# Graph attention: where VectorE loads the two registers of a visit

### Which function is being tuned?

```python
Wh = (h @ W.T).reshape(N, H, D)
attn = (jnp.concatenate([Wh[src], Wh[dst]], axis=-1) * a[None]).sum(-1)
attn = jax.nn.leaky_relu(attn, negative_slope=0.2) + edge_feat @ W_e.T
max_v = jax.ops.segment_max(attn, dst, num_segments=N)
exp_v = jnp.exp(attn - max_v[dst])
denom = jax.ops.segment_sum(exp_v, dst, num_segments=N)
alpha = exp_v / (denom[dst] + 1e-09)
agg = jax.ops.segment_sum(alpha[..., None] * Wh[src], dst, num_segments=N)
```

### What does the change do?

The load of a visit's pair leaves the top of the turn. `foresee` loads the pair of the next visit into two further registers, between the seventh `highest` and the addition of line 1192; `taken` moves them at the top of the next turn into the registers of its slot. The first visit does its own `foresee`. `pairs` gets two more columns, set to zero, since the last visit loads one pair past the end. The other engines go on loading as before.

```diff
+    def foresee(self, eng, i):
+        if (eng, "next") not in self.regs:
+            self.regs[eng, "next"] = [eng.alloc_register(f"pair{k}_{self.nc.next_id()}") for k in range(2)]
+        eng.load(self.regs[eng, "next"], self.pairs[0:1, ds(i * 2, 2)])
+
+    def taken(self, eng, slot):
...
+        for to, since in zip(self.regs[eng, slot], self.regs[eng, "next"]):
+            eng.reg_mov(to, since)
         return self.held(eng, slot)
...
                     if now:
                         i, r, v = now
-                        tile, _ = vis.pair(dve, i, r)
+                        if isinstance(i, int) and i == 0:
+                            vis.foresee(dve, i)
+                        tile, _ = vis.taken(dve, r)
 
                         ev["zmm"].wait(dve, v - R)
                         ev["hot_"].wait(dve, v - R)
                         ev["far_"].wait(dve, v - 1)
                         v_.tensor_scalar(rel[:, r % 2], ...)            # line 1120
...
                     highest(6)
                     if now:
+                        vis.foresee(dve, now[0] + 1)
                         ev["z2_"].wait(dve, v1)
                         v_.tensor_tensor(attn[:, r1], z2[:], efw[:, ds(tile * H, GH)], ALU.add)...   # line 1192
                     highest(7)
```

More of the change, by code:

```diff
@@ L176, in build @@
         meta = psb("meta", [1, 64], I32)
-        pairs = psb("pairs", [1, 2 * PG], I32)
+        pairs = psb("pairs", [1, 2 * PG + 2], I32)
         baseB = psb("baseB", [P, PG])
-        phase_visits(nc, dst, ident, iota, dstf, identf, iotaf, epsc, meta, sums, aux,
+        phase_visits(nc, dst, ident, iota, dstf, identf, iotaf, epsc, meta, pairs, sums, aux,
                      visit_base, visit_pair)
@@ L192, in build, with phase_visits @@
         phase_last(env, x3, shares, WlT, WrT, bl, gamma, beta, out)
-def phase_visits(nc, dst, ident, iota, dstf, identf, iotaf, epsc, meta, sums, aux,
+def phase_visits(nc, dst, ident, iota, dstf, identf, iotaf, epsc, meta, pairs, sums, aux,
                  visit_base, visit_pair):
@@ L294, in _ @@
                 v.memset(epsc[:], EPS)
+                v.memset(pairs[:, 2 * PG:2 * PG + 2], 0)
                 v.memset(st[:], 0.0)
@@ L402, in serve @@
             sp.wait_ge(self.page_done, pg * users + 1)
-            sp.dma_start(self.pairs[:], self.visit_pair[ds(pg, 1), :]).then_inc(self.page_loaded, 16)
+            sp.dma_start(self.pairs[:, 0:2 * PG], self.visit_pair[ds(pg, 1), :]).then_inc(self.page_loaded, 16)
             sp.dma_start(self.baseB[:], self.visit_base[ds(pg, 1), :].to_broadcast([P, PG])).then_inc(self.page_loaded, 16)
@@ L438, in pair @@
         eng.load(regs, self.pairs[0:1, ds(i * 2, 2)])
+        return self.held(eng, slot)
+    def foresee(self, eng, i):
[3 more added lines that the diff above has]
+    def taken(self, eng, slot):
+        if (eng, slot) not in self.regs:
+            self.regs[eng, slot] = [eng.alloc_register(f"pair{k}_{self.nc.next_id()}") for k in range(2)]
+        for to, since in zip(self.regs[eng, slot], self.regs[eng, "next"]):
+            eng.reg_mov(to, since)
         return self.held(eng, slot)
```

### Where does the old version spend its time?

One profiled execution on the slowest core, in us unless ns is written; L12 is line 12 of the kernel. 1 busy time (PEld: TensorE's weight loads), 2 busy tenths in 40 slices (PEclk: granted clock), 3 DMA queues, 4 the chain that ended last, 5 costly groups with the idle time before them and its releaser, 6 DMA issues. The chain is left out here.

```text
span 9635.5 us, 148504 instructions
## 1 busy us (share of the span) xinstructions
PE 5277.9 (55%) x37721; PEld 4676.9 (49%) x38033; DVE 5573.5 (58%) x18424; ACT 2440.8 (25%) x8016; POOL 6481.2 (67%) x6790
## 2 busy tenths in 40 slices
PE   6677777777713333333334777777773333333334
PEld 5555555556513333333334777777773333333333
DVE  6899999999862222222236888888884222222223
ACT  2466666666540000000013333333332000000001
POOL 2566666666527777777744777777772777777774
PEclk6899999999955555555557888888886555555556
DMA  5222222222132222222222222222223222222223
GB/s 195 57 49 49 48 49 49 49 49 49 43 86 53 53 53 53 53 53 53 53 71 78 59 60 59 59 60 59 59 59 97 53 53 53 53 53 53 53 53 104
DMA packets 485154, 587.47 MB, mean 61 GB/s; under 512 B 234979, under 2 KB 363559, under 8 KB 485069
## 3 DMA queue, kind: packets, MB, share of 16 engines
q0 software_dynamic: 227104, 500.09, 20.3%
q1 hardware_dynamic: 257742, 86.41, 3.6%
q10 hardware_dynamic: 224, 0.10, 0.0%
HBM read 520.64 MB, written 65.45 MB: 61 GB/s over the span
## 5 line engine op out<-in xcount | busy, mean ns | idle before, releaser
L471 POOL DMA_INDIRECT s_rows<-table,s_slots x3328 | 3162.0, 950 | 1095.6 <-issue 1003.9
L1329 PE MATMUL s_pagg<-s_hot,s_rows 128*128 128x128 f32 x6656 | 1546.7, 426 | 2693.5 <-DMA s_rows<-table,s_slots 2693.5
L1329 PEld LDWEIGHTS s_pagg<-s_hot,s_rows 128*128 128x128 f32 x6656 | 1440.2, 328 | 2800.0 <-issue 2800.0
L471 POOL DMA_INDIRECT a_rows<-table,a_slots x1664 | 1582.7, 951 | 783.4 <-issue 476.7
L471 POOL DMA_INDIRECT p_rows<-table,p_slots x1664 | 1582.3, 951 | 553.3 <-issue 506.9
L1498 PE MATMUL p_pagg<-p_hot,p_prod 128*128 128x128 f32 (+1 forms) x9984 | 1453.3, 318 | 545.6 <-issue 491.3
L1313 DVE TENSOR_TENSOR sums<-sums,s_pagg 128x128 f32 x416 | 120.1, 289 | 2799.3 <-PE s_pagg L1329 2799.3
L1498 PEld LDWEIGHTS p_pagg<-p_hot,p_prod 128*128 128x128 f32 (+1 forms) x9984 | 1418.5, 221 | 580.5 <-issue 580.5
L1098 DVE TENSOR_REDUCE a_tmax<-a_pz 128x4 f32<-128x512 f32 x1664 | 1132.5, 685 | 20.3 <-PE a_pz L908 9.1
L908 PE MATMUL a_pz<-a_partsT,a_pick 96*128 96x128 bf16 x6656 | 695.9, 230 | 168.4 <-DVE a_tmax L1098 114.3
L905 PE MATMUL a_pz<-a_ident,a_far 128*128 128x512 bf16 x1353 | 561.6, 415 | 217.4 <-DVE a_tmax L1098 123.9
(11 more groups left out here) (260 smaller groups left out, 7614.1 us busy)
## 6 DMA issues: line engine op xcount, KB each, us to landing
s_rows<-table,s_slots POOLq DMA_INDIRECT x3328
a_rows<-table,a_slots POOLq DMA_INDIRECT x1664
p_rows<-table,p_slots POOLq DMA_INDIRECT x1664
x<-n_xout SPq DMA_DIRECT2D x42, 448.0 KB
table<-n_hout SPq DMA_DIRECT2D x42, 448.0 KB
t_eft<-in_ef POOLq DMA_DIRECT2D x14, 960.0 KB
shx<-t_fac SPq DMA_DIRECT2D x14, 960.0 KB, 5.6
p_fac<-shx SPq DMA_DIRECT2D x208, 64.0 KB
```

Source lines behind the costliest of these rows:

```text
L471: g.indirect_dma_start(rows[:, r, t, 0:width], None, table, bass.IndirectOffsetOnAxis(slots[:, r * G + t:r * G + t + 1], 0)).then_inc(land ...
L1329: ins = pe.matmul(pagg[:, q, 0:P], rows[:, r, t, :], hot[:, q, t, :], start=(t == 0), stop=(t == G - 1))
```

### What were the times without the change?

| what | us |
|---|---|
| median of 3 runs (9628.3 to 9633.77) | 9630.01 |
| the profiled execution's own time | 9637.17 |
| its span | 9635.5 |
| attention phase, first to last start of line 1120 | 276.9 to 2595.7 |
| VectorE busy between 276 and 2600 | 2149.13 of 2324.00 |
| TensorE busy between 276 and 2600 | 1758.39 |
| GpSimd busy between 276 and 2600 | 1582.71 |
| VectorE idle before line 1120 in four turns in a row | 0.98, 0.40, 0.40, 0.30 |

### What happened to the run time?

Change in run time: -1.2%.

| what | before | after |
|---|---|---|
| median, us | 9629.15 (4 runs, 9626.53 to 9633.77) | 9510.6 (4 runs, 9505.44 to 9536.83) |
| ratio, 95% interval | | 0.9882 [0.9863, 0.9901] |
| the profiled execution's own time, us | 9637.17 | 9536.83 |
| its span, us | 9635.5 | 9535.2 |
| first and last start of the rel operation | 276.9 and 2595.7 | 279.6 and 2492.9 |

The kernel became 1.2% faster, by 118.6 us between the medians. The attention phase holds all of it: from its first rel operation to its last it takes 2213.3 us in place of 2318.8. The file has grown, so that line 1120 is now 1136, line 1192 is 1209, line 1098 is 1112, line 1211 is 1228, and the load stands at line 446.

What follows compares the result with a forecast made beforehand. The prediction took VectorE to bound the attention phase; 73 us gained at the top less 25 us lost in the middle gave 48 us, 0.5%, hence 9582 us, between 9552 and 9614.

Steps and rivals of the forecast that it cites:

- What bounds the phase: Attention phase: VectorE sets the pace, idle 9.1 us for TensorE's products but 110.5 us for its own sequencer ahead of line 1120.
- The term of the top: Ahead of line 1120 at the turn's top: removing the load saves 0.35 us a visit on average, 73 us in all.
- The term of the middle: Ahead of line 1192: the moved load adds 0.12 us of new idle time a visit, 25 us over 208 visits.
- The strongest way to the other side: Middle load waits out the seventh maximum, its 0.6 us falling into the packed stretch: about 9682 us; slower by over 0.2%: 0.05.

### Why was the prediction wrong in size?

The time was forecast at 9582 us, between 9552 and 9614, and measured at 9510.6: the way was right, the gain was 118.6 us where 48 were expected.

**Main cause, shown.** The attention phase is bound by VectorE, and ahead of the rel operation at the top of each turn VectorE stood still because its sequencer was busy loading two registers. With the load gone from there, the mean distance from the start of the last weighting to the start of the rel operation (line 1120, which needs the loaded address) fell from 1.069 to 0.610 us, 0.459 us a turn, 95 us of the 105.5 by which the phase shortened. With the load put back at the top beside the one in the middle, that distance was 1.037 us and the kernel took 9615.1 us, against 9517.3 for the changed kernel and 9625.4 for the kernel before on the same chip.

**What bounds the phase: right.** The forecast read VectorE's few waits for TensorE (9.1 us in all) as the sign that a turn is as long as VectorE makes it. The phase shortened by 105.5 us, and the waits for TensorE's products didn't grow (3.1 us after).

**The term of the top: mis-sized, 0.35 us a turn forecast, 0.46 measured.** The forecast said that without the load the rel operation "could follow at about 1053.2, as the weighting ends", and took only the idle time that the profile prints. But packed operations of VectorE start before the record of their predecessor ends. The rel operation now follows 0.469 us after the start of a weighting whose record lasts 0.55 us, in three of four turns. There a gap that vanishes gives back its printed length and the overlap that it prevented, 0.08 us more. Behind the branch a gap remains (0.98 us in the median before, 0.47 after), and its distance fell by 0.50 us where 0.43 were forecast. So of the 0.11 us that the term lacked, the overlap is 0.06 (0.459 less the 0.395 by which the printed idle time fell), and the other 0.05 is printed idle time that the forecast had set too low. In "Summary: the profiler window per engine type", the Trainium skill's page "Perfetto Trace Analysis" says that a VectorE record runs from execution in the ALU to the acknowledged write. By that a successor may start inside the record of its predecessor, and the trace agrees (0.469 against 0.55 us).

**The term of the middle: the step that failed outright, 0.12 us a turn forecast, 0.01 to 0.02 measured.** The load now stands between the seventh of the eight maxima and the attn operation (line 1192). The forecast let it begin with the seventh maximum, its predecessor in program order, and counted 0.45 us of slack from there. But the sequencer had already handed that maximum over while the sixth was running. In the median turn of the changed kernel the load starts 0.35 us before the seventh maximum does, the arithmetic of the attn operation comes 0.23 us after it, and that operation starts at 0.60 us as ever. From the start of the load to that operation are thus 0.95 us. Where the load comes late the operation follows it after 0.68 us (0.80 less 0.12 behind the maximum), so a spare of about 0.27 us is what keeps the load hidden. It is used up only in 13 of 206 turns, 11 of them behind the loop's branch: there the load starts between 0.03 us ahead of the maximum and 0.12 us behind it, and the operation comes up to 0.2 us late. The kernel without the load in the middle took 9511.4 us against 9517.3 with it, and the distance in question was 0.601 against 0.613 to 0.619 us. In "DVE / Act Engine Instruction (TENSOR_ADD, Activation, etc)", the Trainium skill's page "Perfetto Trace Analysis" says that the sequencer pushes an instruction into a wait queue and is then ready for the next. By that rule the load need not wait for the maximum ahead of it, and the trace agrees (it starts 0.35 us ahead of it).

**The strongest way to the other side: wrong in its mechanism.** The forecast's way to a slower kernel, 9682 us, had the load begin only when the seventh maximum is done. No turn shows that: the latest load starts 0.12 us after the start of that maximum, whose record lasts 0.68 us.

**What the forecast left out: 0.06 us a turn.** The distance from rel to the first maximum shrank by 0.045 us, the rest of the turn by 0.017. One part is seen in the trace: the top operation (line 1129, now 1145) follows rel by 0.14 us in place of 0.20 (1062.67 to 1062.81 after, 1053.59 to 1053.79 before), 0.05 us less in the mean. With the load put back at the top it followed by 0.20 us again in the median turn, so this part hangs on the load's place too. Where the rest went was not tested, and its size isn't firm: in a second profile of the changed kernel the two distances shrank by 0.062 and 0.041 us. Together, in the first profile: 0.459 - 0.011 + 0.045 + 0.017 = 0.510 us a turn.

**What stays open.** The median fell by 118.6 us in one comparison and by 108.2 in the other, the profiled pair by 100.3. The changed kernel's eight executions spread from 9505 to 9537 us. Two of them were profiled, with spans of 9535.2 and 9519.0 us: 7.1 of the 16.2 us between them lie in the attention phase and 9.9 behind it (the phase starts 0.8 us later in the faster one). Executions of one and the same kernel thus differ by about as much as the two comparisons do, and most of it behind the phase that was changed; what causes it isn't known.

### What carries over to other kernels?

A register load of half a microsecond cost next to nothing here where VectorE still had 0.95 us of work ahead of the next operation that waits for the sequencer, and 0.46 us where that operation was ready and waited for its address. So look at the sequencer's rows, not only at the engine's, put the load where the engine has more work in hand than the load and the arithmetic behind it take, and count that work before a second load goes there: with two loads in the middle, the second cost 0.43 us a turn, and the kernel took 9606.9 us.

Take the price of a gap from the distance of the two starts, before and after. Where the gap vanished, the printed idle time was 0.08 us short of it, a sixth.

The loop's branch still leaves a distance of 1.03 us in every fourth turn in place of 0.47, 0.56 us for each of 51 branches, about 29 us. That is the next thing to look at here, for instance with a longer loop body; it wasn't tried.

### What did the runs show of the hardware?

- In the kernel before, a register load of two integers from SBUF took VectorE's sequencer 522 to 631 ns (median 532), ScalarE's 478 to 508 (495) and SyncE's 467 to 488 (473). The Trainium skill's page "DMA: Bandwidth & Descriptors", under "Latency and other measured facts", puts the floor of a `tensor_load` at about 600 ns; the medians here were shorter on all three engines, and the measurement decides.
- While VectorE worked, its sequencer ran ahead of it: at the load's place in the middle, the load started 0.35 us before the operation ahead of it in the median turn, also in the turns behind the loop's branch; but in 12 of 206 turns, 10 of them behind the branch, it had fallen behind, by up to 0.12 us. With two loads there the median lead fell to 0.22 us.
- Two loads back to back took their full time one after the other: with two loads in the middle, in one turn they started at 1061.35 and 1061.91 us and lasted 0.53 us each.
